# Smaller pieces and other orders at the entry of a four-block attention and feed-forward kernel

**Profiler page.** How to read it: one execution, slowest core, us unless ns; L and a number is a source line. 1 busy time by engine, 2 the same in 40 slices (tenths; PEclk the granted TensorE clock), 3 DMA queues, 4 the chain that set the end, 5 groups by cost and what they waited for, 6 DMA issues and landing times.

```text
span 159.3 us, 2921 instructions
## 1 busy us (share of the span) xinstructions
PE 150.8 (95%) x998; PEld 110.6 (69%) x998; DVE 114.0 (72%) x345; ACT 86.4 (54%) x166; POOL 59.0 (37%) x111
## 2 busy tenths in 40 slices
PE   7989998999999989999999999999999899999993
PEld 7844457656655736564574699898998677899892
DVE  1257998997589759895399489585597957973732
ACT  3358235882547419636794684644626749737400
POOL 3772067199500000440002684746067543260000
PEclk9999999999999999999999999999999999999999
DMA  5999343534000430000000000000000000002024
GB/s 153 336 401 217 60 110 85 156 82 107 12 0 4 110 85 4 0 2 0 0 6 0 0 0 4 0 0 4 0 0 0 2 4 0 0 0 68 0 70 132
DMA packets 6990, 8.82 MB, mean 55 GB/s; under 512 B 832, under 2 KB 5056, under 8 KB 6848
## 3 DMA queue, kind: packets, MB, share of 16 engines
q1 hardware_dynamic: 6832, 7.73, 17.9%
q0 software_dynamic: 144, 0.92, 2.5%
HBM read 5.23 MB, written 1.05 MB: 39 GB/s over the span
## 4 chain that ended last, share of the span: by engine, by line
PE 73%; DVE 11%; ACT 4%; SPq 4%; issue 3%; DMA 1%; POOL 1%; DVEq 0%; POOLq 0%
PE turn L609 8%; PE turn L573 6%; PE exp L546 6%; PE exp L609 6%; PE score L609 5%; PE score L519 5%; DVE max L1201 5%; PE turn L689 4%; SPq L406 3%; PE score L659 3%; PE exp L475 2%; PE turn L439 2%; PE score L684 1%; PE score L683 1%; PE score L522 1%
## 5 line engine op out<-in xcount | busy, mean ns | idle before, releaser
L1027 POOL TENSOR_SCALAR var_eps<-mean_var 128x4 f32<-128x4 f32 x16 | 3.7, 233 | 79.8 <-DVE mean_var L1110 79.7
L1201 DVE TENSOR_REDUCE max<-score 128x4 f32<-128x308 f32 x64 | 27.3, 472 | 3.7 <-PE score L519 2.0
L843 ACT ACTIVATE probs<-exp 128x512 f32<-128x512 f32 x40 | 22.5, 599 | 7.5 <-PE exp L548 7.1
L768 ACT ACTIVATE x_hat<-x_sb,minus_mean_rstd,rstd 128x128 f32<-128x128 f32 x48 | 20.1, 485 | 8.1 <-POOL minus_mean_rstd L1032 8.1
L519 PE MATMUL score<-k_stack,q_stack 96*128 96x320 f32 x64 | 22.3, 398 | 1.2 <-DVE max L1201 0.7
L546 PE MATMUL exp<-q_stack,k_stack 128*128 128x512 f32 x48 | 19.5, 451 | 0.0
L1104 DVE BATCH_NORM_STATS2 bn_stats<-x_sb 128x6 f32<-128x128 f32 x64 | 14.5, 279 | 6.4 <-DMA x_sb<-in_x 6.3
L519 PEld LDWEIGHTS score<-k_stack,q_stack 96*128 96x128 f32 x64 | 11.6, 193 | 7.9 <-DVE max L1201 4.9
L1030 POOL TENSOR_TENSOR rstd<-var_eps,minus_half 128x4 f32<-128x4 f32 x16 | 16.6, 1038 | 0.0
L573 PE MATMUL turn<-probs,v_block 128*32 128x512 f32 x128 | 15.6, 599 | 0.0
L1036 POOL TENSOR_SCALAR x_hat<-x_sb,mean_var,rstd 128x128 f32<-128x128 f32 x16 | 13.0, 812 | 0.0
(11 more groups left out here) (204 smaller groups left out, 333.2 us busy)
## 6 DMA issues: line engine op xcount, KB each, us to landing
q_stack<-hi SPq DMA_DIRECT2D x24, 64.0 KB, 2.0
late_sb<-in_late SPq DMA_DIRECT2D x1, 1395.5 KB, 10.9
x_sb<-in_x SPq DMA_DIRECT2D x4, 256.0 KB, 5.5
k_stack<-in_selector POOLq DMA_DIRECT2D x1, 896.0 KB, 10.3
q_stack<-lo SPq DMA_DIRECT2D x12, 64.0 KB, 2.1
out<-x_sb SPq DMA_DIRECT2D x3, 256.0 KB, 2.3
ints_sb<-in_ints SPq DMA_DIRECT2D x1, 576.0 KB, 4.5
early_sb<-in_early SPq DMA_DIRECT2D x1, 460.5 KB, 4.9
```

Of the source, the lines that this page charges most:

```text
L768: last = nc.scalar.activation(xh[:, b, t], xs[:, b, t], ACT.Identity, bias=shift[:, b, t:t + 1], scale=rstd[:, b, t:t + 1])
L843: nc.scalar.activation(pr[:, b % 2, c], M.bank(key)[:], ACT.Exp, scale=HD ** -0.5).then_inc(M.freed_sem(key), 1)
L1201: nc.vector.tensor_reduce(mx[:, b, t, HG * g:HG * g + HG], s_[:, :, 0:KV], AX.X, ALU.max).then_inc(M.freed_sem(key), 1)
```

**Old kernel.**

| what | value |
| --- | --- |
| time, median of 3 | 161.75 us (161.26 to 167.39) |
| profiled execution | 161.18 us, span 159.3 us |
| granted TensorE clock, mean | 1.00 |
| PE, DVE, ACT, POOL busy | 150.8, 114.0, 86.4, 59.0 us |
| instructions | 2921 |

**Task.**

```python
def layernorm(x):
    return (x - mean(x)) / sqrt(var(x) + 1e-5)

# attention of 16 heads of 8; tril over (512, 77)
Q, K, V = layernorm(x) @ Wq.T + bq, ctx @ Wk.T + bk, ctx @ Wv.T + bv
scores = where(tril, einsum('bhqd,bhkd->bhqk', Q, K) / sqrt(8), -inf)
x = x + softmax(scores) @ V @ Wo.T + bo
# feed-forward with weights quantized to -1, 0, 1
q = lambda W: clip(round(W / (mean(abs(W)) + 1e-5)), -1, 1)
x = x + relu(layernorm(x) @ q(W1).T + b1) @ q(W2).T + b2
# attention of one head of 128, no mask
q, k, v = layernorm(x) @ Wq + bq, ctx @ Wk + bk, ctx @ Wv + bv
x = x + softmax(q @ k.T / sqrt(128)) @ v
# gated feed-forward, integer weights scaled by 1/127
n = layernorm(x)
x = x + (silu(n @ wg.T) * (n @ wu.T)) @ wd.T
```

**Modification.**

- The third transfer (`EARLY`) is cut: it now holds the context of batch 0 only (561 columns in place of 921). The context of all batches and the weights of the later queries follow in a transfer of their own (`NEXT`); the masks and `NEXT` are issued ahead of x of batch 2.
- The first x hat has one tile on ScalarE, two on VectorE, one on GpSimd. All others keep three and one.
- `queries0` becomes four steps, one per group; their order among the steps is as it was.
- The keys of the other batches are placed on ScalarE (one head position) and VectorE (three, in place of two); GpSimd's call is gone.
- `WARM` is 12 in place of 15. `STREAM` has 36 multiplications in place of 32, at other steps.
- The weights' ternary form no longer goes through the buffer `below`.
- The orders of TensorE, ScalarE and VectorE and the assignment of steps to rings are changed in many places, over all four blocks; the core below shows those of the entry.

```diff
-WARM = 15
-ACT_TILES = 3
+WARM = 12
+POOL_TILE = TILES - 1
+
+
+def act_tiles(l, b):
+
+    return 1 if (l, b) == (0, 0) else 3
...
-EARLY = {"wk0": G * 96, "bk0": 96, "headmask": HG, "ctx": B * KV, "wq0": P, "bq0": 1}
+EARLY = {"wk0": G * 96, "bk0": 96, "headmask": HG, "ctx0": KV}
+NEXT = {"ctx": B * KV, "wq0": P, "bq0": 1}
...
-        ("k0", 0), ("xT", 0, 0), ("q0",), ("s", 0, 0, 0), ("s", 0, 1, 0), ("s", 0, 2, 0), ("s", 0, 3, 0),
-        ("xT", 0, 1), ("s", 0, 0, 1), ("s", 0, 1, 1), ("s", 0, 2, 1), ("s", 0, 3, 1), ("q", 1), ("s", 0, 0, 2),
-        ("k0", 1), ("k0", 2), ("s", 0, 1, 2), ("s", 0, 2, 2), ("s", 0, 3, 2), ("s", 0, 0, 3), ("s", 0, 1, 3),
-        ("s", 0, 2, 3), ("xT", 0, 2), ("s", 0, 3, 3), ("v0", 0), ("m", 0), ("v0", 1), ("p", 0, 0), ("q", 2),
...
+        ("k0", 0), ("xT", 0, 0), ("q0", 0), ("q0", 1), ("q0", 2), ("q0", 3), ("s", 0, 0, 0), ("s", 0, 1, 0),
+        ("s", 0, 2, 0), ("s", 0, 3, 0), ("xT", 0, 1), ("s", 0, 0, 1), ("s", 0, 1, 1), ("s", 0, 2, 1), ("s", 0, 3, 1),
+        ("q", 1), ("k0", 1), ("s", 0, 0, 2), ("k0", 2), ("s", 0, 1, 2), ("s", 0, 2, 2), ("s", 0, 3, 2),
+        ("s", 0, 0, 3), ("s", 0, 1, 3), ("s", 0, 2, 3), ("s", 0, 3, 3), ("v0", 0), ("xT", 0, 2), ("m", 0), ("v0", 1),
+        ("p", 0, 0), ("q", 2), ("s", 1, 0, 0), ("p", 0, 1), ("s", 1, 0, 1), ("s", 1, 0, 2), ("s", 1, 0, 3),
+        ("p", 0, 2), ("s", 1, 1, 0), ("s", 1, 1, 1), ("p", 0, 3), ("s", 1, 1, 2), ("s", 1, 1, 3), ("s", 1, 2, 0),
+        ("p", 0, 4), ("s", 1, 2, 1), ("p", 0, 5), ("s", 1, 2, 2), ("s", 1, 2, 3), ("p", 0, 6), ("at", 0, 0, 0),
...
-STREAM = {("s", 0, 2, 1): 5, ("xT", 0, 2): 1, ("m", 0): 4, ("s", 2, 3, 0): 2, ("p", 2, 0): 1,
-            ("ab", 2, 0): 1, ("sim", 2): 2, ("xT", 3, 0): 1, ("y", 2, 2, 0): 5, ("sim", 3): 2, ("gu", 0, 1): 5,
-            ("xT", 3, 1): 3}
+STREAM = {("m", 0): 6, ("s", 1, 2, 0): 1, ("p", 0, 7): 1, ("s", 1, 3, 3): 1, ("s", 3, 3, 2): 1,
+            ("xT", 1, 2): 1, ("sim", 2): 3, ("xT", 3, 0): 2, ("y", 2, 2, 0): 9, ("sim", 3): 5, ("gu", 0, 1): 4,
+            ("xT", 3, 1): 2}
...
             sp.dma_start(ew[:], early).then_inc(early_in, 16)
             sp.dma_start(xs[:, 1], x_dram[1]).then_inc(x_in[1], 16)
+            sp.dma_start(mw[:], masks).then_inc(masks_in, 16)
+            sp.dma_start(nw[:], next_).then_inc(next_in, 16)
             sp.dma_start(xs[:, 2], x_dram[2]).then_inc(x_in[2], 16)
-            sp.dma_start(mw[:], masks).then_inc(masks_in, 16)
             sp.dma_start(lw[:], late).then_inc(late_in, 16)
...
                 stream(M.bank(key), key)
+                if (l, b) == (0, 0):
+                    pe.wait_ge(first_in, 16)
                 pe.wait_ge(ln_xh, norm_at[l, b] + 1)
                 pe.wait_ge(ln_xh_pool, norm_at[l, b] + 1)
+                if (l, b) == (0, 0):
+                    pe.wait_ge(ln_xh_dve, 1)
...
             def project_q(b):
                 M.claim(pe, ("q", b))
+                if b == 1:
+                    pe.wait_ge(next_in, 16)
...
+                    pe.wait_ge(next_in, 16)
                     g0, gs, bs = 2 * (n - 1), 2, slice(1, B)
                 nb = bs.stop - bs.start
+                src = ctx_[:, bs] if n else E["ctx0"].unsqueeze(1)
...
-            def queries0():
-
-                M.wait_taken(pe, ("xT", 0, 0))
-                for g in range(G):
-                    M.claim(pe, ("q0", g))
-                    nc.tensor.matmul(M.bank(("q0", g))[0:96, :], E["wq0x3"][:, g * 96:(g + 1) * 96], xt[:, 0],
-                                     start=True, stop=True).then_inc(M.full_sem(("q0", g)), 1)
+            def queries0(g):
+
+                if g == 0:
+                    M.wait_taken(pe, ("xT", 0, 0))
+                M.claim(pe, ("q0", g))
+                nc.tensor.matmul(M.bank(("q0", g))[0:96, :], E["wq0x3"][:, g * 96:(g + 1) * 96], xt[:, 0],
+                                 start=True, stop=True).then_inc(M.full_sem(("q0", g)), 1)
...
+                if (b, t, g) == (0, 0, 0):
+                    pe.wait_ge(masks_in, 16)
                 stream(M.bank(key), key)
                 if b == 0 and t == 0:
                     M.wait_taken(pe, ("q0", g))
@@ -512,9 +533,8 @@
                     if b == 0:
                         pe.wait_ge(kzero, 2)
                         pe.wait_ge(kfirst, 2)
-                        pe.wait_ge(masks_in, 16)
                     if b == 1:
-                        pe.wait_ge(krest, 3)
+                        pe.wait_ge(krest, 2)
...
-                for t in range(ACT_TILES):
+                for t in range(act_tiles(l, b)):
...
             copy_xT(0, 0)
             place_keys_first(3)
-            queries0_hi(range(0, 2))
+            queries0_hi((0,))
+            queries0_hi((1,))
             x_hat(0, 1)
-            queries0_hi(range(2, G))
+            queries0_hi((2,))
+            queries0_hi((3,))
             copy_xT(0, 1)
             q_hi(1)
             keys_hi(1)
             x_hat(0, 2)
             keys_hi(2)
+            place_keys_rest(2)
             copy_xT(0, 2)
-            place_keys_rest(2)
             take_max(0)
             exp(0, 0)
+            exp(0, 1)
             q_hi(2)
...
-                for t in range(ACT_TILES, TILES):
+                for t in range(POOL_TILE, TILES):
...
-            def place_keys_rest(j):
-
-                for n in range(1, 3):
-                    M.wait_taken(pool, ("k0", n))
-                nc.gpsimd.tensor_scalar(kst[0:96, 1:B, :, j * KP:j * KP + KV].rearrange("p b g k -> p g b k"),
-                                        k_rest.bitcast(F32), E["headmask"][0:96, j:j + 1], None,
-                                        ALU.mult).then_inc(krest, 1)
...
-            place_keys_rest(3)
             rstd_of(0, 3)
...
+            def x_hat_tile(l, b):
+
+                dve.wait_ge(ln_rstd, norm_at[l, b] + 1)
+                for t in range(act_tiles(l, b), POOL_TILE):
+                    last = nc.vector.tensor_scalar(xh[:, b, t], xs[:, b, t], mv[:, b, t, 0:1], rstd[:, b, t:t + 1],
+                                                   ALU.subtract, ALU.mult)
+                last.then_inc(ln_xh_dve, 1)
...
-                    if i:
-                        dve.wait_ge(wq_done, 1)
-                    nc.vector.tensor_scalar(below[:], L[name], thr[:, 2 + i:3 + i], None, ALU.is_lt).then_inc(dprep, 1)
+                    nc.vector.tensor_scalar(dst[:], L[name], thr[:, 2 + i:3 + i], None, ALU.is_lt).then_inc(dprep, 1)
                     dve.wait_ge(dprep, 3 + i)
-                    nc.vector.scalar_tensor_tensor(dst[:], L[name], thr[:, i:i + 1], below[:], ALU.is_gt,
+                    nc.vector.scalar_tensor_tensor(dst[:], L[name], thr[:, i:i + 1], dst[:].bitcast(F32), ALU.is_gt,
                                                    ALU.subtract).then_inc(wq_done, 1)
...
             ln_stats(0, 0, 0)
             ln_stats(0, 0, 1)
+            x_hat_tile(0, 0)
             ln_stats(0, 1, 0)
...
             maxima(0, 1, 1)
             queries0_lo(2)
+            ln_stats(0, 2, 0)
             maxima(0, 2, 1)
+            maxima(0, 3, 1)
+            ln_stats(0, 2, 1)
             queries0_lo(3)
-            maxima(0, 3, 1)
-            maxima(0, 0, 2)
-            ln_stats(0, 2, 0)
-            ln_stats(0, 2, 1)
             q_lo(1)
             keys_lo(1)
+            maxima(0, 0, 2)
             maxima(0, 1, 2)
             maxima(0, 2, 2)
...
             maxima(0, 3, 3)
+            ln_stats(0, 3, 0)
             max_parts(0)
-            place_keys_rest(range(2))
             values0(0)
-            ln_stats(0, 3, 0)
+            place_keys_rest((0, 1, 3))
+            ln_stats(0, 3, 1)
             values0(1)
-            ln_stats(0, 3, 1)
             maxima(1, 0, 0)
...
```

More of the change, by code:

```diff
@@ L201 @@
         "k1": SCORE, "kq": SCORE, "bq": SCORE, "v1": SCORE, "p": EXP, "k0": EXP, "q": EXP, "pT": EXP}
[L202 to L220, removed]
@@ new lines @@
+ELSEWHERE = {("ab", 0, 0): EXP, ("ab", 1, 0): EXP, ("ab", 1, 1): EXP, ("ab", 2, 0): SCORE, ("ab", 2, 1): TURN,
+             ("ab", 3, 0): TURN, ("ab", 3, 1): TURN, ("bq",): SCORE, ("gamma",): EXP, ("gate", 0, 0): SCORE,
+             ("gate", 0, 2): EXP, ("gate", 1, 2): TURN, ("gate", 2, 0): EXP, ("gate", 2, 2): EXP,
+             ("gate", 3, 1): TURN, ("gate", 3, 2): SCORE, ("h", 0, 0): SCORE, ("h", 0, 1): EXP,
+             ("h", 0, 2): EXP, ("h", 1, 1): SCORE, ("h", 1, 2): EXP, ("h", 1, 3): EXP, ("h", 2, 1): SCORE,
+             ("h", 2, 3): SCORE, ("h", 3, 0): EXP, ("h", 3, 1): EXP, ("h", 3, 2): EXP, ("h", 3, 3): EXP,
+             ("k1",): SCORE, ("m", 3): EXP, ("oT", 2): TURN, ("oT", 3): EXP, ("pT", 0): SCORE, ("pT", 1): SCORE,
+             ("pT", 2): TURN, ("pT", 3): EXP, ("q", 1): SCORE, ("q", 2): TURN, ("sim", 0): SCORE,
+             ("sim", 1): TURN, ("sim", 2): TURN, ("up", 0, 0): SCORE, ("up", 0, 1): TURN, ("up", 0, 2): SCORE,
+             ("up", 1, 1): TURN, ("up", 1, 2): SCORE, ("up", 2, 1): SCORE, ("up", 3, 0): EXP,
```

(97 more changed lines are left out.)

**Forecast.** VectorE was taken to bound the kernel until about 31 us, then nearly full TensorE to about 120 us. 161.75 - 1.1 (entry) - 0.8 (orders) = 159.85 us; predicted 159.8 us, range 157.9 to 161.5.

**Outcome.** Faster: a run takes 1.2% less time than it did.

The changed kernel takes 159.43 us (median of five, 159.20 to 161.72) against 161.96 us before. The ratio is 0.9884, 95% interval 0.9851 to 0.9918: faster by 1.2%, which is 1.9 us. The profiled execution took 160.40 us, its span is 158.6 us.

A forecast was written before the change was run, and what follows sets the result against it.

The forecast's parts named there:

- The start, 1.1 us earlier: Entry: the turn of x hat starts at about 7.7 us instead of 8.78, a 1.1 us gain carried to the first maxima.
- the last thing ahead of the turn: Entry: with one x hat tile on ScalarE, GpSimd's tile is last before the turn, ending at 7.46 us.
- Three warm-up calls fewer free 1.3 us for the first keys: Entry, TensorE: six passes fewer, 1.3 us; first keys can start at about 6.1 us if their shorter transfer has landed.
- One more head of keys costs VectorE 1.0 us: Key placing before 31 us: VectorE's extra head adds 1.0 us where it is scarce; two heads took 2.04 us.
- The orders give about 1.0 us back at VectorE ahead of 31 us: VectorE, 14 to 27 us: earlier batch 2 statistics and values ahead of keys recover about 1.0 us of idle time.
- 0.8 us from the new orders behind 31 us: TensorE from 31 us on: new orders win 0.8 us of its idle time.
- The 4.1 us of idle time: TensorE behind 120 us: up to 4.1 us of idle time could be won, the last transfer being part of it.
- a held-up VectorE and new waits in the full stretch, 164.2 us: VectorE late at 30 us, 1.0 us; new TensorE waits until about 120 us, 2.5 us; no separate chance given.

**Why the prediction was right on the time and wrong in three of its terms.**

The prediction said 159.8 us and 159.43 us was measured; the gain is 1.9 us in the forecast and by the measured ratio. The agreement is in part luck: a cost of 1.0 us that did not exist was set against a gain of 1.0 us of which only 0.2 to 0.5 us came.

**Main cause.** The gain has two sources. One is the new entry (the shorter third transfer, the masks earlier, x hat on three engines, 12 warm-up calls). Put alone into the kernel before, it took 160.48 us (ratio 0.9938, 1.0 us): its first maxima start 0.98 us earlier and everything up to the end moves along. Within the entry the shorter third transfer is the main cause, since TensorE's first real work, the keys, needs it. With the long transfer put back TensorE waited for it until 7.28 us, and the time from the landing of x to the turn of x hat grew from 4.40 to 5.27 us; with the split of x hat taken back it was 4.68 us. The other source is the new orders. With the old entry they took 160.18 us (ratio 0.9909). In the traces they shorten the part from batch 3's maxima to the end from 86.5 to 86.0 us, the part from batch 3's queries to those maxima from 24.04 to 23.68 us, and what lies ahead by 0.2 to 0.5 us.

**The start, 1.1 us earlier: right in size, by another path.** From x to the turn it went from 5.38 to 4.40 us, 0.98 us. The start on the clock of the trace moved by less, 8.78 to 8.10 us, as x landed 0.3 us later in that execution. What the prediction took for the last thing ahead of the turn, GpSimd's tile of x hat, was done at 7.85 us; the keys on TensorE released the turn.

**"Three warm-up calls fewer free 1.3 us for the first keys": wrong.** With 15 calls put back the kernel took 159.72 us, no different by the ratio, and the turn started at 8.12 us in place of 8.10. The sum took all passes as alike, but they got faster during the warm-up (421 ns at first, 275 ns later): 30 of them took 5.63 us in this trace, 24 of them 5.49 us in the changed kernel's. In the kernel before, the warm-up's end at 7.42 us and the first keys at 7.35 us stood side by side, and I read the warm-up as the releaser; the prediction named the shorter transfer only as a condition. In an execution of the kernel before with nothing but its late orders changed, so with the same long transfer and 15 calls, the warm-up ended at 6.85 us and the row read

```profile
7.76 0.73 PE L441 MATMUL exp<-first_sb,early_sb 4*96 4x308 f32 x2 [0.91 <-DMA early_sb<-in_early]
```

Two limits lay within some tenths of each other, and which ended last changed from execution to execution. Putting the long transfer back moved the keys from 6.40 to 7.28 us; putting the three calls back moved them to 6.55 us.

**"One more head of keys costs VectorE 1.0 us": wrong.** I divided 2.04 us by two. The two calls were not alike: the shorter took 683 ns and the longer 1432 ns. By tile, the kernel before:

```profile
L1146 DVE TENSOR_SCALAR k_stack<-probs,early_sb x2: 683/1058/1432, 27.2 to 28.5; 96x924 fp32r<-96x924 f32 x2
...
L1056 POOL TENSOR_SCALAR k_stack<-probs,early_sb x1: 2610/2610/2610, 25.5 to 25.5; 96x924 fp32r<-96x924 f32 x1
```

The long one began at 27.19 us, while GpSimd's call on the same tiles ran until 28.13 us (25.52 + 2.61), and it ended 0.5 us behind that. With GpSimd's call gone, three calls take 1.91 us, 0.64 each from start to start, so VectorE's part became 0.13 us shorter and not 1.0 us longer. With one head given back to GpSimd, but done before VectorE began, VectorE's two took 1.30 us and the kernel 159.78 us. The Trainium skill, page "SBUF — State Buffer", section "SBUF: two separate sides", says that VectorE's two-port operations and GpSimd share a port pair which one of them locks for a whole instruction, while the other fully blocks. The rows agree with that in the main: the call that met GpSimd ended 0.49 us behind GpSimd's end, somewhat less than the 0.64 to 0.69 us that a whole call takes. It took 1430 to 1434 ns in all four traces in which the two met, always started 1.67 us after GpSimd's, and 690 to 702 ns in the six in which they did not. But VectorE's two short calls just ahead of it, which also lay within GpSimd's, weren't stretched (0.20 and 0.22 us, against 0.18 and 0.23 us without GpSimd). No run here moved the call while leaving all else alone, so the lock itself is the page's account.

**"The orders give about 1.0 us back at VectorE ahead of 31 us": not borne out as a term.** It was there to pay for the 1.0 us above. Neither existed at that size, and the two errors cancelled, which was luck. From the first maxima to batch 3's queries the new orders, with the cheaper key placing in them, save 0.50 us with the old entry and 0.20 us with the new one.

**0.8 us from the new orders behind 31 us: right in size.** It is 0.37 us between batch 3's queries and its maxima, and 0.5 us behind. The 4.1 us of idle time named for the part behind 120 us were read off too large a window: the span ends at 159.3 us, so TensorE's idle time there was 3.4 us. I had looked for the gain in TensorE's idle time, and one place of it is seen directly. The kernel before, around the third block's last x hat:

```profile
126.47 0.71 PE L609 MATMUL turn<-v,probs 77*128 77x128 f32 x4
...
127.67 0.63 PE L439 MATMUL exp<-first_sb,x_hat 128*128 128x128 f32 x4 [0.49 <-issue]
```

and the changed kernel:

```profile
126.70 1.05 PE L629 MATMUL turn<-v,probs 77*128 77x128 f32 x8
...
127.59 0.60 PE L454 MATMUL exp<-first_sb,x_hat 128*128 128x128 f32 x4
```

TensorE stood idle for 0.49 us ahead of a turn, while the other half of an output stood behind it in the order, at 128.13 us. The changed kernel does that half first (eight multiplications in a row) and reaches the same turn 0.08 us earlier in its span, with the other half, about 0.45 us of work, already done. No run tested this swap by itself.

What the middle could have brought was partly lost. The new orders reach the turn of batch 2's maxima 1.1 us sooner after batch 3's queries (8.5 us in place of 9.6), but the first score tile of batch 3 can't start: it waits for twelve transfers that SyncE issues one behind the other, and starts 10.9 us behind the queries in every trace. The wait before and after:

```profile
PE score L519 <- DMA q_stack<-lo: 0.4, 1, 0.4
```

```profile
PE score L539 <- DMA q_stack<-lo: 1.1, 1, 1.1
```

0.7 us of the 1.1 us went into this wait.

**The rival, "a held-up VectorE and new waits in the full stretch, 164.2 us": did not happen.** It needed 2.5 us of new waits; the one that grew on TensorE is the one just shown, by 0.7 us, and all stretches behind batch 3's queries got shorter.

**What to carry to other kernels.**

Where two things end within some tenths of each other ahead of a step, the row names only one: shorten the transfer and the filler separately before crediting either. Divide no group's time by its count when another engine works on the same tiles; ask for the shortest and the longest of the group. In an order that is fixed by hand, look for a step that waits for another engine ahead of one that could run: such a pair stood in a stretch of TensorE here that its new order made 0.5 us shorter. And a chain of transfers of fixed length (10.9 us here) should have its producer moved earlier before the work in front of it is made shorter.

**What the hardware showed that I had not expected.**

- With 12 calls and the long transfer TensorE waited 0.88 us ahead of the keys, and its clock was at 0.72 from 8 to 14 us; all ten executions had a lowered clock, and the kernel took 163.27 us. With 15 calls, the same transfer and x hat on two engines it took 160.18 us, with 12 calls and the short transfer 159.43 us. In these runs, then, three calls fewer did no harm beside the shorter transfer and came with a lowered clock beside the long one; why isn't shown. Even so the clock fell for a time in some executions of nearly all kernels here, the one before among them (161.09 us at 0.999, 162.92 us at 0.979 on the same chip), and a fall went with about 1 us or more.
- The Trainium skill, page "TensorE: Matmul & The Clock Gate", section "HAM oscillation — how this bites in real kernels", describes waits for a transfer that drop the array to its lower clock, so that the work behind them runs slowly. The traces agree only in part. With waits of 0.88 and 1.16 us for the third transfer the clock fell to 0.5, from about 9.6 and 8.1 us; with waits of 0.70 and 0.91 us in two other traces it stayed at 1.00 up to the end; and in two traces it fell at 9.3 and 9.9 us with at most 0.2 us of idle time ahead of the keys. So what made it fall stays open.
- The warm-up's passes are not of one price: 30 of them took 6.44, 6.25, 5.87 and 5.63 us in four executions, as single ones lasted 421 ns at first and 275 ns later, and the change came at another time in each.
